# A scan kernel with experts: five C products on GpSimd instead of four, and the first tokens' output normalised on ScalarE

### What is the reference?

```python
def mamba(x):                                    # 256 inner channels, 16 states
    ...
    h = exp(dt * a) * h + (dt * u) * b           # scan over tokens, for every channel and state
    y = sum_over_states(h * c)                   # "C product", then the sum over states
    y = (y + u * d) * silu(z)
    return residual + y @ out_proj_w + out_proj_b
def moe(x):                                      # 8 experts, top 2
    h = relu(x @ W1[e]); y = h @ W2[e]
    return sum_over_e(combine[:, e] * y)
x = x + layernorm(mamba(layernorm(x)))
x = x + layernorm(moe(layernorm(x)))
```

### What was edited?

GpSimd takes the C products of states 2, 4, 7, 9 and 11. The C row of the fifth is spread into a part of `gates`. GpSimd's power for the variance of `r` is moved ahead of the last B product (step 31), which then waits for the normalised x of the first sub-block. The first sub-block's output is normalised on ScalarE, with a bias that GpSimd computes in two small operations; GpSimd still adds `full`. In the second sub-block, the last expert's first matmul and its ReLU stand one place earlier.

```diff
-    POOL_C = (2, 5, 8, 11)
+    POOL_C = (2, 4, 7, 9, 11)
+    BEHIND = 1
...
-        c_own = [trow[:, q * SUB[0]:(q + 1) * SUB[0]] for q in range(len(POOL_C))]
+        c_own = [trow[:, q * SUB[0]:(q + 1) * SUB[0]] for q in range(len(POOL_C) - 1)] + [gates[:, 0:SUB[0]]]
...
+        shift = sb("shift", ST[0])
...
-        EXPERTS_LAST = [17.02] + [17.4 + 0.2 * e for e in range(1, n_exp)]
+        EXPERTS_LAST = [17.02] + [17.4 + 0.2 * e for e in range(1, n_exp - 1)] + [17.25 + 0.2 * (n_exp - 1)]
...
                 if j < SUBS - 1:
                     pool.wait_ge(rstd_done["o"], j + 1)
-                    for t in range(ST[j]):
-                        last = gp.tensor_scalar(tile(acc[j], t), tile(acc[j], t), mv["o"][j][:, 2 * t:2 * t + 1],
-                                                rs["o"][j][:, t:t + 1], ALU.subtract, ALU.mult)
-                    last.then_inc(o_normed, 1)
-                    pool.wait_ge(o_normed, j + 1)
+                    means = mv["o"][j][:, :].rearrange("p (t k) -> p t k", k=2)[:, :, 0]
+                    gp.tensor_tensor(shift[:, :], means, rs["o"][j][:, 0:ST[j]], ALU.mult).then_inc(shift_ready, 1)
+                    pool.wait_ge(shift_ready, 1)
+                    gp.tensor_scalar(shift[:, :], shift[:, :], -1.0, 1.0, ALU.mult, ALU.mult).then_inc(shift_ready, 1)
+                    pool.wait_ge(o_normed, ST[j])
                     pool.wait_ge(full_ready, j + 1)
                     gp.tensor_tensor(fin[j][:, :], acc[j][:, :], full[j][:, :], ALU.add).then_inc(out_ready, 1)
...
-            pieces = [(*WHEN["rstd_r"], lambda j: rstd("r", j, ST[j])), (*WHEN["rstd_y"], lambda j: rstd("y", j, ST[j])),
+            pieces = [(LAST + 1, WHEN["rstd_r"][1], lambda j: rstd("r", j, ST[j])), (*WHEN["rstd_y"], lambda j: rstd("y", j, ST[j])),
...
+                if n == STEPS - BEHIND:
+                    rstd("r", 0, ST[0])
+                    pool.wait_ge(xc_ready, ST[0])
                 pool.wait_ge(b_loaded(s), 32)
...
+            def norm_out(j):
+                if j == 0:
+                    act.wait_ge(shift_ready, 2)
+                    for t in range(ST[j]):
+                        ac.activation(tile(acc[j], t), tile(acc[j], t), ACT.Identity, bias=shift[:, t:t + 1],
+                                      scale=rs["o"][j][:, t:t + 1]).then_inc(o_normed, 1)
...
-            pieces += [(*WHEN["take_y"], take_y), (*WHEN["take_xn1T"], take_xn1T), (*WHEN["exp_logits"], exp_logits)]
+            pieces += [(*WHEN["take_y"], take_y), (*WHEN["take_xn1T"], take_xn1T), (*WHEN["exp_logits"], exp_logits), (18.9, LAST + 2, norm_out)]
```

More of the change, by code:

```diff
@@ L77, in mamba_moe @@
     VECTOR_HALF = tuple(range(0, states, 2))
-    POOL_C = (2, 5, 8, 11)
+    POOL_C = (2, 4, 7, 9, 11)
+    BEHIND = 1
     OPEN = 3
-    assert len(POOL_C) * SUB[0] <= 2 * inner + 2 * T and all(b - a > 1 for a, b in zip(POOL_C, POOL_C[1:]))
+    assert len(POOL_C) * SUB[0] <= 2 * inner + 2 * T + H * T and all(b - a > 1 for a, b in zip(POOL_C, POOL_C[1:]))
     GROUPS = ((0, 1), (1, 2), (2, 4), (4, 8), (8, 12), (12, 16))
@@ L224, in mamba_moe @@
             sem(n) for n in ("e_exp", "e_square", "dt_half", "dt_ready", "later_ready", "dtu_first", "dtu_ready"))
+        shift_ready = sem("shift_ready")
         dtu_second, hc_first, y_bank = sem("dtu_second"), sem("hc_first"), sem("y_bank")
```

### Where does the old version spend its time?

One profiled execution on the slowest core, in us unless ns is written; L12 is line 12 of the kernel. 1 busy time (PEld: TensorE's weight loads), 2 busy tenths in 40 slices (PEclk: granted clock), 3 DMA queues, 4 the chain that ended last, 5 costly groups with the idle time before them and its releaser, 6 DMA issues.

```text
span 151.8 us, 2623 instructions; the slowest of 8 cores (150.5 to 151.8 us)
## 1 busy us (share of the span) xinstructions
PE 110.0 (72%) x481; PEld 67.8 (45%) x481; DVE 130.8 (86%) x311; ACT 90.4 (60%) x220; POOL 93.4 (61%) x89
## 2 busy tenths in 40 slices
PE   5889889994793073017494866658999999999950
PEld 1243433320320020006374564557558778879940
DVE  2598977989999899999999999995899989487862
ACT  3039458396999977864747756626458973432420
POOL 4309230499999995999999999999303000030083
PEclk9999999997555555555555555987999999999995
DMA  3730004899993599980000024530000000000002
GB/s 80 166 130 0 2 9 91 168 376 302 270 322 158 111 312 391 286 215 0 0 2 0 0 62 69 52 96 6 2 0 0 0 4 2 0 0 4 0 4 69
DMA packets 6684, 14.27 MB, mean 94 GB/s; under 512 B 470, under 2 KB 4566, under 8 KB 5644
## 3 DMA queue, kind: packets, MB, share of 16 engines
q1 hardware_dynamic: 6668, 14.11, 33.4%
HBM read 13.75 MB, written 0.36 MB: 93 GB/s over the span
## 4 chain that ended last, share of the span: by engine, by line
PE 28%; issue 22%; DVE 20%; POOL 20%; ACT 5%; DMA 2%; POOLq 1%; DVEq 1%; ACTq 0%
POOL db L550 9%; PE HT L924 7%; PE Y L760 6%; PE G L936 5%; DVE db L1155 3%; POOL hc L534 3%; DVE hs L1172 3%; POOL db L521 3%; PE HT L810 2%; PE G L804 2%; DMA xt<-x_before 2%; POOL acc L468 2%; PE G L760 1%; POOL db L518 1%; DVE hc L1021 1%
## 5 line engine op out<-in xcount | busy, mean ns | idle before, releaser
L760 PE MATMUL Y<-fw,hc 128*128 128x128 f32 x128 | 27.2, 364 | 11.7 <-POOL hc L534 8.3
L550 POOL TENSOR_TENSOR db<-dtu,b_bc 128x768 f32<-128x768 f32 x16 | 28.9, 1849 | 1.8 <-DVE dtu L1120 1.8
L760 PEld LDWEIGHTS Y<-fw,hc 128*128 128x128 f32 x128 | 21.8, 191 | 16.7 <-issue 15.5
L521 POOL TENSOR_TENSOR db<-dtu,b_bc 128x1024 f32<-128x1024 f32 x8 | 18.9, 2359 | 0.9 <-DVE dtu L1116 0.9
L924 PE MATMUL HT<-xn1T,w_sb 128*128 128x384 f32 (+1 forms) x64 | 16.7, 383 | 0.1
L1172 DVE TENSOR_TENSOR_SCAN hs<-HT,db 128x770 f32<-128x770 f32 x8 | 14.0, 1751 | 0.4 <-POOL hc L534 0.4
L518 POOL TENSOR_TENSOR db<-dtu,b_bc 128x512 f32<-128x512 f32 x8 | 10.5, 1310 | 6.0 <-DVE dtu L1113 6.0
L1172 DVE TENSOR_TENSOR_SCAN hs<-G,db 128x770 f32<-128x770 f32 x8 | 14.0, 1749 | 0.2 <-POOL hc L534 0.2
L461 POOL TENSOR_TENSOR rs_r<-rs_r,neg_half 128x3 f32<-128x3 f32 (+1 forms) x2 | 1.4, 710 | 19.7 <-DVE rs_r L978 19.7
L718 ACT ACTIVATE hT<-HT 128x384 f32<-128x384 f32 x16 | 7.8, 490 | 9.0 <-PE HT L924 8.9
L936 PE MATMUL G<-w_sb,hT 128*128 128x128 f32 x96 | 13.0, 278 | 0.0
(11 more groups left out here) (196 smaller groups left out, 265.6 us busy)
## 6 DMA issues: line engine op xcount, KB each, us to landing
b_bc<-b_rows SPq DMA_DIRECT2D x6, 1024.0 KB, 10.6
w_sb<-w SPq DMA_DIRECT2D x2, 1024.0 KB, 21.7
b_bc<-b_rows SPq DMA_DIRECT2D x4, 256.0 KB, 5.4
b_bc<-b_rows SPq DMA_DIRECT2D x2, 512.0 KB, 7.6
trow<-c_rows SPq DMA_DIRECT2D x4, 192.0 KB, 8.0
rw<-rest_w SPq DMA_DIRECT2D x1, 513.5 KB, 6.7
dtu<-c_rows SPq DMA_DIRECT2D x1, 512.0 KB, 10.6
u_own<-c_rows SPq DMA_DIRECT2D x1, 512.0 KB, 15.9
```

The lines of the kernel that those rows point to most:

```text
L521: last = gp.tensor_tensor(halves(big(db, s)), halves(dtu[BEFORE][:, :]), b_bc[:, s * T:(s + 1) * T].unsqueeze(1).to_broadcast([P, H, T]), ...
L550: gp.tensor_tensor(halves(flat_db(n))[:, :, 1:], of_sub(dtu[OWN], j), part(b_bc[:, s * T:(s + 1) * T], j).unsqueeze(1).to_broadcast([P, H, ...
L760: return mm(dst, src, first("ident"), start=start, stop=stop, is_transpose=True)
```

### How fast was the old version?

| | |
|---|---|
| time, median of 3 runs | 152.97 us (152.77 to 153.42) |
| profiled execution | 153.38 us, span 151.8 us on its slowest core |
| PE busy | 110.0 us (72%) |
| DVE busy | 130.8 us (86%) |
| ACT busy | 90.4 us (60%) |
| POOL busy | 93.4 us (61%) |
| chain that ended last | PE 28%, issue 22%, DVE 20%, POOL 20%, ACT 5% |
| costliest POOL group | L550 db, 128x768, x16: 28.9 us, 1849 ns each |

### What was predicted before the run?

GpSimd was taken to set the pace in the first sub-block, with VectorE nearly as full. From 152.97 us, +1.6 us for the fifth C product and -0.5 us in the tail gave 154.1 us, range 153.1 to 154.9.

### Faster or slower?

The edit cost 1.1% of the run time.

The changed kernel takes 154.59 us (median of 6 runs, 154.23 to 155.60), beside 152.76 us for the kernel before in the same runs (152.50 to 153.42): ratio 1.0111, interval 1.0078 to 1.0143, so slower by 1.8 us, or 1.1%. The profiled execution has a span of 153.6 us on its slowest core, against 151.8 us; the median of cores 0 to 3 went from 150.9 to 152.8 us and that of cores 4 to 7 from 150.7 to 152.4 us, so the loss is on every core.

The account below looks back on a forecast made before the run.

Parts of the forecast that it names:

- GpSimd's queue: First sub-block: a fifth C product ahead of state 11's delays that product and the scan of state 14, +1.6 us.
- the way from that scan to the tail: Scan of state 14 through output projection, normalised x and experts: a chain, passing on the whole +1.6 us.
- The late B product: B product put behind the normalised x: costs nothing, as GpSimd idles 2.5 us before that power anyway.
- The tail: End of the kernel: last power starting sooner and the last expert's first matmuls issued earlier, together about -0.5 us.
- Its first term: Last token tile: its power, held up by GpSimd after the variance is ready, starts sooner, returning some 0.25 us.
- The second term: Last expert: first matmuls issued earlier can remove most of the 0.39 us that VectorE waits for its product.
- the two terms that it missed: The B product behind the normalised x at no cost; earlier last-expert matmuls removing most of VectorE's 0.39 us wait.

### Why was the prediction right, and where a step missed?

**The main cause: GpSimd's queue.** The kernel is slower because the fifth C product lengthens GpSimd's full queue, and VectorE waits for it. The prediction said that GpSimd has no gap in the first sub-block, that the C product of state 11 stands last in its queue, and that a fifth product ahead of it delays the scan of state 14 by one product, 1.63 us. That is what happened. The queue runs without a gap from 60.48 us to past 97 us, and from the first scan to the scan of state 14 it takes 33.46 us where it took 31.84 us: +1.62 us of the measured +1.8 us. With the fifth product alone in the kernel before, this stretch takes 33.49 us on a core that doesn't also wait for the row transfer of the fifth product, and the spans of cores 0 to 3 grow by 2.0 us, a part of it from that wait on other cores; with the four old products put back and the rest of the change kept, it takes 31.83 us and the spans are within 0.03 us of the kernel before. VectorE was spared a product, 0.85 us from start to start. But its waits for GpSimd's products in this stretch, four of 0.05 to 0.19 us before, became three of 0.9 us and two small ones, from 0.6 to 3.0 us in sum.

**How much of it is the place in the queue.** The prediction counted one product's length and didn't say that order could change it. With the product of state 11 moved one place ahead in GpSimd's queue, the work being the same, the stretch takes 32.46 us, 1.0 us less, and VectorE's waits are 2.1 us in sum. So the last product's place makes 1.0 us of the loss. The other 0.62 us go with the two waits of 0.9 us before the scans of states 7 and 12; whether another order would remove these too was not tried.

**Passed on in full.** The prediction took the way from that scan to the tail for a chain that gives nothing back. From the scan of state 14 to the first normalised x, and from the first `mix` to the routing of the second sub-block, the stretches are 5.97, 7.5 and 11.48 us in both kernels, and with the fifth product alone the stretch between these, from the normalised x to the first `mix`, is 15.60 us (15.63 us before). Right.

**The late B product: this step was wrong.** The prediction called it free, because GpSimd idles there and the result isn't needed soon. It is free for GpSimd, but not for VectorE beside it: both lengthened, GpSimd's product from about 0.75 to 1.25 us and VectorE's from 0.40 to 0.89 us, and the stretch from the normalised x to the first `mix` grew by 0.25 us. Put back in its place, the B product leaves VectorE's at 0.40 us and that stretch at 15.60 us.

**The tail: right in kind, too large.** The prediction gave it -0.5 us. Its first term, 0.25 us because GpSimd is free sooner for the last power, measured 0.23 us (1.31 to 1.08 us from the last variance to the last output). ScalarE's three tiles took 1.26 us, not about 1 us, which lies off the path. The second term, most of 0.39 us from issuing the last expert's first matmuls earlier, brought 0.02 us. The matmuls did run earlier, but they pushed back the output matmuls of the expert two before, and the last ReLU needs the buffer that these read: it starts 1.53 us before VectorE's last `mix` in both kernels. That VectorE's wait grew from 0.39 to 0.66 us is not their doing: it is 0.68 us with the fifth product alone and 0.37 us with everything but the fifth product.

The sum was then +1.62 + 0.25 - 0.23 - 0.02 = +1.62 us by stretches, where +1.1 us was predicted and +1.8 us measured; what is left over lies within the spread of the runs. Part of the closeness of 154.1 to 154.59 us is luck: the prediction added to 152.97 us, and the kernel before took 152.76 us in six runs, so 0.2 us of the two terms that it missed, together 0.5 us, were made up by its starting point.

### What carries over to other kernels?

When two engines hand work back and forth and both are full, moving a job from one to the other can cost its whole length on the receiver, 1.62 us here, while the giver's saving turns into waits. Look at which job stands last in the receiver's queue and who waits for it: its place made 1.0 us of these. Before counting on a matmul issued earlier, look at what it pushes back in its own queue, and at who waits for that: the ReLU that was to gain was held by those output matmuls. And before moving an operation of GpSimd into an idle gap, look at what VectorE reads at that moment.

### What did the runs show of the hardware?

- A GpSimd product and VectorE operations that each read two tensors from SBUF lengthen each other. In the changed kernel GpSimd's product started at 112.87 us and took 1.25 us, for about 0.75 us elsewhere; VectorE's scan of two SBUF tensors began at 112.91 us, kept its 0.69 us and ended at 113.60 us; VectorE's product, begun at 113.52 us, took 0.89 us for 0.40 us. All eight cores show 1.25 us, and 0.88 or 0.89 us. With one operand in PSUM this was not seen: on the same core VectorE's 128x256 products with `G` and `CB` took 0.39 to 0.41 us at 103.19 and 104.71 us beside GpSimd's products, and 0.41 us at 112.58 us, for most of which GpSimd was idle. The Trainium skill, "SBUF — State Buffer", section "SBUF: two separate sides", has VectorE and GpSimd share a port pair under an exclusive lock, held for a whole instruction, which also counts for a VectorE operation with two SBUF inputs against a GpSimd operation that reads SBUF. The traces agree that these two contend, and each product is longer by about 0.5 us. They don't show a wait for the whole of the other: after the scan's end at 113.60 us a full product of 0.75 us would have ended near 114.35 us (an estimate from these rows), and GpSimd's ended at 112.87 + 1.25 = 114.12 us. Nor do they show that the first to start wins: GpSimd's product started 0.04 us before the scan, and it was the one that lost.
- The landing of a row transfer varies from core to core and from run to run. The fifth C row, 192 KB, took 9.2 to 11.1 us on the eight cores of the changed kernel and 10.8 to 12.4 us with the fifth product alone, where it made GpSimd wait 1.06 us on the core with 12.4 us, 0.22 and 0.34 us on two others and not at all on the rest.
- With the same program, in the kernel before and in the changed kernel, the projection stretch from the second sub-block's first scan to the first `xc` takes either about 7.5 or 8.3 to 8.4 us on a core, and the granted clock goes with it. In the changed kernel it was 0.87 and 0.83 of full speed from 103 to 113 us on cores 2 and 7, which took the longer time, and 1.00 on the other six; in the kernel before it was 0.95 and 0.93 on cores 1 and 6, which took the longer time, and again 1.00 on the other six. On core 7 of the changed kernel it stood at 0.50, that is 1.2 of 2.4 GHz, from 103 to 105 us, where the stretch begins.
